# Broadcast rows of a logit factor: one padded TensorE transpose and a spreading DMA instead of four broadcast transposes

### What is the reference?

```python
Xw = X @ Wv + bv
sj = Xw @ aw[:d, 0]
si = Xw @ aw[d:, 0]
e = leaky_relu(sj[:, None, :] + si[:, :, None] + ab[0], 0.2)
alpha_matrix = A * exp(e)
transition = alpha_matrix / (sum(alpha_matrix, axis=-1, keepdims=True) + 1e-12)
H = 0; Xk = X
for k in range(3):                    # two hops with the 1024x1024 transition
    H = H + Xk @ Wk[k] + bk[k]
    Xk = einsum('bij,bjd->bid', transition, Xk)
x = layernorm(x + relu(H))
# second layer: q, k, v = x W; w = sum((q k^T / 8) * adj, axis=-1)
x = layernorm(x + softmax(w, axis=nodes) * v)
```

### Which lines change?

In the slots with a back batch, `si_rows` (four transposes, each of one factor column broadcast to 128 columns) is replaced. VectorE copies the four factor columns of a half into a tile padded with zeros to 128 columns; TensorE transposes this tile once, which gives four rows of 128; ScalarE copies the four rows from PSUM to SBUF; SyncE stores them (2 KB) in a DRAM scratch, waits for the store, and loads them from there with a broadcast to 128 partitions (256 KB), into the free first halves of `xw`; ScalarE copies that, 128x512, into the PSUM bank `si_b[h]`. The products of VectorE start one tile of hop two later, and the eighth tile gets two. The loads of adjacency units 4 to 11 are issued behind these transfers and ahead of the second half of `x`. The first slot, with no back batch, keeps the four transposes.

```diff
--- before.py
+++ after.py
@@ -109,6 +109,11 @@
         x1t_lo = z_cat[:, NT // 2:NT, :].rearrange("p a b -> p (a b)").rearrange("p (c n) -> p c n", c=DC)
 
 
+        si_pad = sb("si_pad", [P, NH, P])
+        si_four = sb("si_four", [TPH, NH, P])
+        si_row = [xw[:, 2 * h:2 * h + 2, 0:D] for h in range(NH)]
+        si_dram = nc.dram_tensor("si_dram", (NH, TPH, P), F32, kind="Internal").ap()
+
         hop = [psum(f"hop{i}", [P, 512]) for i in range(2)]
         si_b = [psum(f"si_b{i}", [P, HALF]) for i in range(NH)]
         gen = [psum(f"gen{i}", [P, 512]) for i in range(3)]
@@ -141,7 +146,8 @@
 
 
         LO_AT_HOP2 = ((), (), (), (), (0, 1), (2,), (3,), (4,))
-        M_AT_HOP2 = ((0, 1), (2, 3), (4, 5), (6, 7), (8, 9), (10, 11), (12,), (13,))
+        M_AT_FIRST = ((0, 1), (2, 3), (4, 5), (6, 7), (8, 9), (10, 11), (12,), (13,))
+        M_AT_HOP2 = ((), (0, 1), (2, 3), (4, 5), (6, 7), (8, 9), (10, 11), (12, 13))
         XW_AT_FIRST = (0, 1, 2, 4, 6, 8, 9, 10)
         LO_LEFT = sum(len(us) for us in LO_AT_HOP2)
 
@@ -154,6 +160,11 @@
         s_xt = [sem(f"s_xt{i}") for i in range(XC)]
         s_adja = [sem(f"s_adja{i}") for i in range(UNITS)]
         s_adjs = [sem(f"s_adjs{i}") for i in range(SR)]
+        s_si_out = [sem(f"s_si_out{i}") for i in range(NH)]
+        s_si_in = [sem(f"s_si_in{i}") for i in range(NH)]
+        si_pad_done = sem("si_pad_done")
+        si_four_done = sem("si_four_done")
+        si_four_kept = sem("si_four_kept")
         s_xn = [sem(f"s_xn{i}") for i in range(NH)]
         s_out = [sem(f"s_out{i}") for i in range(NH)]
         s_last = sem("s_last")
@@ -304,6 +315,14 @@
                              adj[g].rearrange("(n p) j -> p n j", p=P)[:, it, h * HALF:(h + 1) * HALF])\
                     .then_inc(s_adjs[v % SR], 16)
 
+            def spread_si(f, h):
+
+                sp.wait_ge(si_four_kept, nth(f - 1, NH, h + 1))
+                sp.dma_start(si_dram[h], si_four[:, h, :]).then_inc(s_si_out[h], 16)
+                sp.wait_ge(s_si_out[h], nth(f - 1, 16, 16))
+                sp.dma_start(si_row[h], si_dram[h:h + 1].rearrange("o (a n) p -> o a (n p)", a=2).to_broadcast([P, 2, D]))\
+                    .then_inc(s_si_in[h], 16)
+
             def load_weights(group, sem_):
                 for dst, src in group:
                     sp.dma_start(dst, src).then_inc(sem_, 16)
@@ -348,10 +367,15 @@
                         sp.dma_start(xn[:, tiles, :],
                                      x[g].rearrange("(n p) d -> p n d", p=P)[:, tiles, :]).then_inc(s_xn[h], 16)
                     if front and h == 0:
-                        load_adj_a(f, XC)
+                        if back:
+                            spread_si(f, 0)
+                        for u in range(XC, 8):
+                            load_adj_a(f, u)
+                        if back:
+                            spread_si(f, 1)
+                        for u in range(8, MR):
+                            load_adj_a(f, u)
                 if front:
-                    for u in range(XC + 1, MR):
-                        load_adj_a(f, u)
                     if not has_prior(f):
                         load_weights(((wqk_raw, WqkT), (wvT_raw, WvT)), s_par_rest)
                         sp.dma_start(bk_rows, bk.rearrange("(o k) d -> o (k d)", o=1).to_broadcast([P, K * D]))\
@@ -530,6 +554,16 @@
             def g_hi_columns(f):
                 nc.scalar.copy(y_cat[:, :, D:YL], factor[:, :, 1:2].to_broadcast([P, NT, 2])).then_inc(g_hi_done, 1)
 
+            def keep_si(f, h):
+
+                act.wait_ge(si_four_done, nth(f - 1, NH, h + 1))
+                nc.scalar.copy(si_four[:, h, :], si_b[h][0:TPH, 0:P]).then_inc(si_four_kept, 1)
+
+            def si_copy(f, h):
+
+                act.wait_ge(s_si_in[h], nth(f - 1, 16, 16))
+                nc.scalar.copy(si_b[h][:, :].rearrange("p (a b) -> p a b", a=2), si_row[h]).then_inc(si_done, 1)
+
             def a_hi_unit(f, g, back, u):
                 h, jt = divmod(u, NT)
                 if back and jt == 0:
@@ -620,6 +654,8 @@
                 if front:
                     for nt in range(NT):
                         y_hi_tile(f, nt)
+                        if back and nt == 5:
+                            keep_si(f, 0)
                         if not back and nt in (1, 4):
                             w10_hi_copy(nt // 4)
                     g_hi_columns(f)
@@ -643,6 +679,11 @@
                     if tail and it == 0:
                         normalise_out(t, NT - 1)
                     if front:
+                        if it == 0:
+                            keep_si(f, 1)
+                            si_copy(f, 0)
+                        if it == 3:
+                            si_copy(f, 1)
                         for u in LO_AT_HOP2[it]:
                             a_hi_unit(f, g, back, u)
                     if it == 5:
@@ -721,6 +762,13 @@
                 .then_inc(s_w2_ready, 1)
             dve.wait_ge(s_w2_ready, 1)
 
+            step(V.memset(si_pad[:, :, :], 0.0))
+
+            def pad_si(f, h):
+
+                dve.wait_ge(factor_done, nth(f, NT, (h + 1) * TPH))
+                V.tensor_copy(si_pad[:, h, 0:TPH], factor[:, h * TPH:(h + 1) * TPH, 2]).then_inc(si_pad_done, 1)
+
             def logit_tile(f, nt):
                 dve.wait_ge(xw2_done, nth(f, NT, nt + 1))
                 V.tensor_tensor(logit[:, nt, :], bank(U_XW2 + nt)[:, D:D + LC], c_add[:, :], ALU.add)\
@@ -898,6 +946,8 @@
                         if nt + 1 < NT:
                             logit_tile(f, nt + 1)
                         y_lo_tile(f, nt)
+                        if back and nt % TPH == TPH - 1:
+                            pad_si(f, nt // TPH)
                 for it in range(NT):
                     if back:
 
@@ -918,7 +968,7 @@
                             dve.wait_ge(stats_done, nth(g, NT, TPH))
                             moments(g, 0, aggr_done, var_done)
                     if front:
-                        for u in M_AT_HOP2[it]:
+                        for u in (M_AT_HOP2 if back else M_AT_FIRST)[it]:
                             alpha_unit(f, u)
                 if front and not back:
                     alpha_unit(f, 14)
@@ -1024,13 +1074,19 @@
                                w2_hi[:, c, :], w2_lo[:, c, :], c == 0, c == DC - 1)
                 last.then_inc(xw2_done, 1)
 
-            def si_rows(f, h):
-
-                pe.wait_ge(factor_done, nth(f, NT, (h + 1) * TPH))
-                if h == 0 and has_prior(f):
+            def si_four_rows(f, h):
+
+                pe.wait_ge(si_pad_done, nth(f - 1, NH, h + 1))
+                if h == 0:
+                    pe.wait_ge(z_lo_done, nth(f - 1, NT, TPH))
                     pe.wait_ge(m_done, nth(f - 1, UNITS, UNITS))
                     if has_prior(f - 1):
                         pe.wait_ge(w_part_done, nth(f - 2, SU, SU))
+                nc.tensor.transpose(si_b[h][:, 0:P], si_pad[:, h, :], ident[:, :]).then_inc(si_four_done, 1)
+
+            def si_rows(f, h):
+
+                pe.wait_ge(factor_done, nth(f, NT, (h + 1) * TPH))
                 for n in range(TPH):
                     last = nc.tensor.transpose(si_b[h][:, n * P:(n + 1) * P],
                                                factor[:, h * TPH + n, 2:3].to_broadcast([P, P]), ident[:, :])
@@ -1201,7 +1257,7 @@
                 if front:
                     for nt in range(NT):
                         if back and nt == NT - 2:
-                            si_rows(f, 0)
+                            si_four_rows(f, 0)
                         xw2_tile(f, tail, nt)
                     if not back:
                         si_rows(f, 0)
@@ -1213,7 +1269,7 @@
                             x1_transpose(g, front, 1)
                         hop2_tile(g, it)
                         if front and it == 0:
-                            si_rows(f, 1)
+                            si_four_rows(f, 1)
 
                 if front and not back:
                     for nt in range(NT):
```

### What does the profiler show before the change?

One profiled execution on the slowest core, in us unless ns is written; L12 is line 12 of the kernel. 1 busy time (PEld: TensorE's weight loads), 2 busy tenths in 40 slices (PEclk: granted clock), 3 DMA queues, 4 the chain that ended last, 5 costly groups with the idle time before them and its releaser, 6 DMA issues.

```text
span 686.3 us, 14843 instructions
## 1 busy us (share of the span) xinstructions
PE 667.6 (97%) x4846; PEld 631.3 (92%) x4846; DVE 440.4 (64%) x1346; ACT 350.8 (51%) x832; POOL 390.1 (57%) x443
## 2 busy tenths in 40 slices
PE   9999999999999999999999999999999999999991
PEld 9899988999899998999889998999989999899970
DVE  2835756767557686477675676666756767646476
ACT  3943384355833377352852638525583346714253
POOL 3797676526784178633875257742678317834303
PEclk9999999999999999999999999999999999999996
DMA  9428215355182533626245271625607253233232
GB/s 315 160 63 287 65 48 166 124 165 194 37 259 88 181 109 99 206 76 229 61 126 180 86 249 47 188 103 153 214 31 258 92 163 129 84 101 94 91 110 75
DMA packets 59435, 94.48 MB, mean 138 GB/s; under 512 B 5392, under 2 KB 21904, under 8 KB 59408
## 3 DMA queue, kind: packets, MB, share of 16 engines
q1 hardware_dynamic: 58992, 93.87, 41.9%
q10 hardware_dynamic: 416, 0.27, 0.1%
HBM read 85.72 MB, written 8.39 MB: 137 GB/s over the span
## 4 chain that ended last, share of the span: by engine, by line
PE 93%; ACT 2%; DVE 2%; issue 1%; DMA 1%; POOL 0%; DVEq 0%; POOLq 0%
PE hop L982 9%; PE hop L983 9%; PE hop L984 9%; PE hop L1063 8%; PE hop L1062 8%; PE hop L1064 8%; PE gen L982 7%; PE gen L984 7%; PE gen L983 7%; PE misc L982 2%; PE misc L984 2%; PE misc L983 2%; PE hop L1174 2%; PE si_b L1174 2%; PE si_b L1175 2%; PE hop L1111 2%
## 5 line engine op out<-in xcount | busy, mean ns | idle before, releaser
L390 POOL TENSOR_TENSOR a_lo<-m_unit,a_hi 128x512 fp32r<-128x512 f32 x128 | 163.8, 1297 | 34.9 <-ACT a_hi L538 23.9
L982 PE MATMUL hop<-z_cat,a_hi 128*128 128x256 f32 x512 | 144.8, 283 | 0.0
L984 PE MATMUL hop<-z_cat,a_lo 128*128 128x256 f32 x512 | 144.1, 281 | 0.0
L983 PE MATMUL hop<-z_cat,a_hi 128*128 128x256 f32 x512 | 144.0, 281 | 0.0
L1062 PE MATMUL hop<-y_cat,a_hi 128*128 128x258 f32 x480 | 135.9, 283 | 0.2 <-DVE stage L774 0.2
L1063 PE MATMUL hop<-y_cat,a_hi 128*128 128x258 f32 x480 | 136.0, 283 | 0.0
L1064 PE MATMUL hop<-y_cat,a_lo 128*128 128x258 f32 x480 | 134.3, 280 | 0.0
L478 POOL TENSOR_TENSOR xn<-xw,xn 128x256 f32<-128x256 f32 x64 | 47.1, 736 | 95.1 <-ACT xw L642 95.1
L982 PEld LDWEIGHTS hop<-z_cat,a_hi 128*128 128x128 f32 x512 | 96.4, 188 | 0.0
L983 PEld LDWEIGHTS hop<-z_cat,a_hi 128*128 128x128 f32 x512 | 96.4, 188 | 0.0
L984 PEld LDWEIGHTS hop<-z_cat,a_lo 128*128 128x128 f32 x512 | 96.4, 188 | 0.0
(11 more groups left out here) (193 smaller groups left out, 1502.9 us busy)
## 6 DMA issues: line engine op xcount, KB each, us to landing
m_unit<-adjT_dram SPq DMA_DIRECT2D x128, 256.0 KB, 5.1
stage<-adj_dram SPq DMA_DIRECT2D x128, 256.0 KB, 4.4
stage<-xT_dram SPq DMA_DIRECT2D x32, 256.0 KB, 3.6
xn<-x_dram SPq DMA_DIRECT2D x16, 512.0 KB, 4.8
out_dram<-v_sb SPq DMA_DIRECT2D x14, 512.0 KB, 3.4
out_dram<-v_sb SPq DMA_DIRECT2D x3, 256.0 KB, 2.1
xw<-Wk_dram SPq DMA_DIRECT2D x1, 512.0 KB, 5.7
xn<-bk_dram SPq DMA_DIRECT2D x1, 384.0 KB, 8.1
```

Of the source, the lines that this page charges most:

```text
L390: TT(a_lo[:, jt, cols], m_unit[:, u % MR, :], a_hi[:, jt, cols].bitcast(F32), ALU.subtract)\
L982: mm(o, l_hi, r_hi, start=first, stop=False)
L983: mm(o, l_hi, r_lo, start=False, stop=False)
L984: return mm(o, l_lo, r_hi, start=False, stop=last)
```

### What were the times without the change?

| | before |
|---|---|
| time, median of 3 runs | 686.0 us (685.79 to 686.35) |
| profiled execution, its own time | 688.09 us |
| span of its trace | 686.3 us |
| TensorE matmul busy | 667.6 us (97%) |
| VectorE busy | 440.4 us (64%) |
| ScalarE busy | 350.8 us (51%) |
| GpSimd busy | 390.1 us (57%) |
| share of TensorE in the chain that ended last | 93% |
| the 64 transposes of `si_rows` (L1035), duration of one | 272 ns, overlapping |

### What was expected?

TensorE, 97% busy, was taken to bound the kernel; two transpose groups in seven batches, 14 x 0.26 = 3.7 us, all on the path with additions off it, gave 682.4 us, range 681.0 to 684.8.

### Faster or slower?

Run time went up by 1.4%.

The kernel became slower. It took 695.57 us (median of 6 runs, 693.62 to 698.31) against 686.17 us (median of 6 runs) for the kernel before: ratio 1.0136, 95% interval 1.011 to 1.0162. The forecast was a gain, to 682.4 us. The profiled execution was the shortest of the six (693.62 us, span 691.8 us), so its trace shows a little less than the typical loss.

The account below looks back on a forecast made before the run.

Parts of the forecast that it names:

- TensorE bound, and the gain of the transposes: TensorE never waits at the change; six of eight transposes leave it in seven batches, saving 0.26 us per group, 3.7 us.
- the additions stay off the path: Store, load and copies of the four rows on other engines were to add nothing to the path.
- the loads could be reordered without harm: Adjacency and x loads queue behind the round trip; four move into time with empty queues; no cost in the sum.
- the rival: Sync queue brings x's second half late; GpSimd, VectorE, TensorE wait about 1 us per batch: about 689 us; slower 0.08.
- The slack of the spread rows: ScalarE's copy ends about 314.3; VectorE may start half a microsecond late, with one more tile (2.85 us) before TensorE waits.
- Two more products in the eighth tile: VectorE's last product moves to the eighth tile of hop two, where VectorE is idle for about as long.

Follow-up runs that it names:

- the one with two inputs: Changed kernel with VectorE's copy into the padded tile written as a scalar_tensor_tensor taking the four columns as both inputs: 697.13 us in one run.

### Why was the prediction wrong?

**The main cause.** The transposes did give back what was forecast; two delays that the change brought with it took three times as much. One is a small VectorE copy in front of the padded transpose, shut out by GpSimd in slot 1 and a little too late in the six other slots. The other is a load of x that was issued 5.9 us later in its stage. With the copy moved to ScalarE and the x load issued first, and everything else of the change in place, the kernel took 681.62 us against 685.87 us before it (ratio 0.9929, 0.9902 to 0.9955), inside the range that was forecast for the change; with neither it took 695.57 us. From the transposes of slot 0 to those of slot 7 in the traces, which leaves out the start of the kernel, the repaired kernel is 3.77 us shorter than before; VectorE's copy, put back alone, costs 7.31 us, and the late x on top of it 4.25 us: together the 7.79 us by which the changed kernel is longer than before.

**TensorE bound, and the gain of the transposes: right.** The forecast was 0.26 us for each of 14 groups, 3.7 us in all. With both delays removed, and the starts of the same matmuls set side by side, TensorE gained 0.28 to 0.32 us at each group, 4.27 us in all; half a microsecond of it is lost again between the groups, and over the seven slots the trace is 3.77 us shorter than before. TensorE's busy time in that stretch went from 534.9 to 530.8 us. The forecast took one transpose at 0.17 us. It cost 0.11: the matmul behind it started 0.03 us after it.

**That the additions stay off the path: wrong, in the copy that the forecast did not price.** The forecast followed the four rows from the transpose on, and left out the step in front of it, VectorE's copy of four columns into the padded tile. TensorE comes to that transpose in the middle of the `w2` product and starts nothing behind it before it has run, so this copy stands directly on the path. In slot 1 it lasted 3.27 us instead of 0.16, until GpSimd's run of `tensor_tensor` ended: GpSimd was in the midst of the low parts of z there and went on without a pause to those of the last weights. TensorE waited 3.34 us and then worked for 2.9 us at a granted clock of 0.50, which cost another 1.3 us. In the six slots behind, GpSimd was idle and the copy took 0.16 us, but it came 0.24 us after TensorE wanted it, since VectorE did a product of 0.48 us first: TensorE lost 0.22 us net at this group, where with ScalarE's copy it gained 0.29. Six times 0.5 us make 3 us beside the 4.6 us of slot 1. Moving only the copy to ScalarE took the time from 695.57 to 692.08 us; with x in time the same move was worth 690.08 - 681.62 = 8.5 us, or 7.3 us by the traces from slot 0 to slot 7. The Trainium skill bears on this (SBUF — State Buffer, "Who interferes with whom"): VectorE operations in a mode that uses both ports, and those with two SBUF inputs, share ports with GpSimd, and whoever comes second is blocked fully. By that rule, both forms tried are shut out; the trace agrees, with 3.27 us for the plain copy and 3.27 us for the one with two inputs. That page lets the holder keep the ports for an instruction; here VectorE stayed out through several of GpSimd's instructions, from 57.13 to 60.40, and the measurement decides.

**That the loads could be reordered without harm: wrong, and it was named as the way to lose.** The forecast said that four adjacency loads would move into empty time, which is so, and put the rest of the reordering at nothing in its sum. It gave the late x as the rival with 689 us and a chance of 0.08 for slower. The x load went out 8.3 us behind the second transposes of its slot instead of 2.4 us. The 5.9 us between come from what was put ahead of it for the second half: the in-order sync queue stood 3.0 us for the store, then issued the spread load (0.6 us) and four adjacency loads (2.3 us). The x load landed 4.63 us after GpSimd was ready for it. The step that failed was to check the spread rows against their reader and not the x load against its own. The order could have been worked out: the second store cannot leave before the first tile of hop two, and behind it 1.25 MB of loads come ahead of x. With x issued first and the copy left alone, the kernel took 690.08 us, 5.5 us less than changed. With the copy off VectorE, late x cost 692.08 - 681.62 = 10.5 us by the times, and 7.3 us by the traces from slot 0 to slot 7 (the first of the two traces had a start 2.8 us slower); the rival had put it at 689 - 682.4 = 6.6 us. So the rival was sized about right and given too small a chance.

**The slack of the spread rows: right.** The forecast had si_b filled in time, half a microsecond late at worst. In none of the traces does VectorE wait for si_b, nor TensorE for VectorE's products of the attention matrix, even where the second store needed 4.8 us.

**Two more products in the eighth tile: right.** They stayed in every kernel tried, and in the one with both repairs TensorE's waits before the x1 transposes and the q/k product, 2.8 us in the changed kernel, are gone.

**Left open.** The gain of the repaired kernel by time is 4.25 us and by the trace from slot 0 to slot 7 3.77 us; the difference is within the spread of the starts of the kernel. That GpSimd shut the copy out is read from the ends of the two (60.40 and 60.36, and in the other form 60.58 and 60.56) and from the thirteen copies beside which GpSimd was idle; no run took GpSimd's work away from that place. Whether the change of queue order would gain still more with the loads of si on another queue was not tried.

### What carries over to other kernels?

When a piece of work is taken off the bounding engine, list everything that its in-order queue now waits for, the smallest copy included, and put that copy on an engine that is free at that moment and is not blocked by its neighbour; a four-column copy on VectorE cost 3.3 us of waiting and 1.3 us of half clock in one slot because GpSimd was busy, and 0.5 us in each of six others because it stood behind another product. When a store and its reload join a queue, write down the issue time of every transfer behind them and compare each with its own reader; move those with the earliest reader ahead. And repairs of two waits in a row are not additive: each alone gave 4.3 us by the traces from slot 0 to slot 7 (3.5 and 5.5 us by the times), both gave 11.6 (14).

### What did the runs show of the hardware?

A VectorE operation on 128x4 elements was blocked by GpSimd for 3.27 us, across the ends of three GpSimd instructions, to the end of a fourth; VectorE's operations with one input in PSUM and one in SBUF ran at their usual 0.48 us during the same GpSimd run, and ScalarE's copy in 0.19 us. One such pause of 3.34 us on TensorE was followed by 2.9 us at a granted clock of 0.50, 1.2 GHz. The Trainium skill (TensorE: Matmul & The Clock Gate, "What's actually happening") has the same two levels, 1.2 and 2.4 GHz; the trace agrees.

A 2 KB store to DRAM was through 1.20 us after its issue with the queues empty, 2.99 us behind four loads of 256 KB and 4.8 us behind two transfers of 512 KB.

The start of the kernel differs between the traces. In the trace of before, and in that with ScalarE's copy alone, the 16 small warm-up matmuls took 3.76 us; in the other traces they ran at twice the pace, 2.03 us in the changed kernel, and the first `w2` matmul started at 11.15 instead of 13.12. It is the clock: the trace of before records full clock from 14.24 us on, where the distance of the `w2` matmuls falls from 0.22 to 0.12 us, that of the changed kernel from 5.57 us on. The kernel with ScalarE's copy started slowly, and the one with x issued first in addition, which does nothing else at its start, started fast; so the edits are not the cause. The changed kernel:

```profile
7.71 2.03 PE L1040 MATMUL misc<-ident 128*128 128x128 f32 x16
...
11.15 0.36 PE L1032 MATMUL gen<-w_hi,xt_hi 128*128 128x262 f32 x1 [1.40 <-POOL xt_lo L472]
```

Spans of single traces must therefore be compared from a point behind the start; here this moved the loss from 5.5 us by spans to 7.8 us by the slots. The same holds for busy time: the 3.2 us by which TensorE's fell in the changed kernel come from the start.
